# A transformer layer on eight cores: the first output product of the second attention stands among the last turns of the projection

**Profiler page.** The page is one execution under the profiler, slowest core; times in us unless marked ns, Lnnn a source line. Parts: engine busy times, 40 slices in busy tenths (PEclk is TensorE's granted clock), DMA queues, the critical chain, the costliest instruction groups (busy, mean ns, idle before and its releaser), DMA issues. The chain is left out here.

```text
span 627.6 us, 15741 instructions; the slowest of 8 cores (621.7 to 627.6 us)
## 1 busy us (share of the span) xinstructions
PE 528.8 (84%) x6254; PEld 325.5 (52%) x6254; DVE 465.9 (74%) x845; ACT 419.0 (67%) x823; POOL 294.0 (47%) x381
## 2 busy tenths in 40 slices
PE   3258998998899878787778999998869899999965
PEld 2102232333233333553345888986437888989844
DVE  4597889998999014675986789886985389997375
ACT  2502788797888862445782798998784388889641
POOL 4120444555455531522870565654780165655163
PEclk9755799999999998697995899999996899999998
DMA  4485101000000009203254000001165000000610
GB/s 116 151 144 145 65 7 37 3 1 3 2 3 7 2 1 332 71 2 65 55 111 95 2 3 3 4 5 42 38 116 102 3 2 4 2 5 2 194 76 18
DMA packets 28282, 32.02 MB, mean 51 GB/s; under 512 B 6317, under 2 KB 23863, under 8 KB 27455
## 3 DMA queue, kind: packets, MB, share of 16 engines
q1 hardware_dynamic: 28209, 31.01, 19.9%
HBM read 21.63 MB, written 1.84 MB: 37 GB/s over the span
## 5 line engine op out<-in xcount | busy, mean ns | idle before, releaser
L912 ACT ACTIVATE aa_prob<-aa_psS 128x512 f32<-128x512 f32 x256 | 139.6, 596 | 55.9 <-PE aa_psS L1027 54.1
L930 DVE TENSOR_REDUCE aa_mx<-aa_psM 128x2 f32<-128x1024 f32 x128 | 148.4, 1218 | 16.3 <-PE aa_psM L1034 15.5
L1817 POOL TENSOR_TENSOR tb_lo<-tb_full,tb_hi 128x512 f16<-128x512 f32 x64 | 73.9, 1157 | 78.1 <-ACT tb_full L1762 77.5
L1762 ACT ACTIVATE tb_hi<-b_psS 128x512 f16<-128x512 f32 x144 | 87.9, 610 | 29.0 <-PE b_psS L1652 23.6
L1337 DVE TENSOR_REDUCE tb_nm<-b_psM 128x1 f32<-128x512 f32 (+7 forms) x128 | 91.8, 751 | 14.8 <-PE b_psM L1314 13.7
L1034 PE MATMUL aa_psM<-aa_k,aa_q 48*128 48x512 bf16 x256 | 77.4, 432 | 23.7 <-DVE aa_mx L930 12.2
L1651 PE MATMUL b_psS<-tb_qa,tb_ka 128*128 128x128 f16 x576 | 89.1, 222 | 2.7 <-ACT tb_full L1762 0.6
L870 POOL TENSOR_TENSOR aa_prob<-aa_prob,aa_near 128x256 f32<-128x256 f32 x64 | 46.7, 730 | 93.4 <-ACT aa_prob L912 93.3
L1652 PE MATMUL b_psS<-tb_qb,tb_kb 94*128 94x128 f16 x576 | 88.8, 222 | 0.0
L1762 ACT ACTIVATE tb_full<-b_psS 128x512 f32<-128x512 f32 x144 | 88.0, 611 | 0.0
L1027 PE MATMUL aa_psS<-aa_q,aa_k 51*128 51x512 bf16 x256 | 81.6, 397 | 4.2 <-DMA aa_q<-aa_mT 4.2
(11 more groups left out here) (253 smaller groups left out, 1072.1 us busy)
## 6 DMA issues: line engine op xcount, KB each, us to landing
tw<-in_tw_dram SPq DMA_DIRECT2D x2, 2048.0 KB, 12.5
perm<-in_perm_dram SPq DMA_DIRECT2D x1, 2048.0 KB, 11.7
tb_kb<-tb_ka SPq DMA_DIRECT2D x8, 256.0 KB, 4.7
tb_ka<-tb_ka SPq DMA_DIRECT2D x8, 256.0 KB, 4.2
tb_qa<-in_tw_dram SPq DMA_DIRECT2D x1, 2048.0 KB, 9.6
tb_ka<-in_tw_dram SPq DMA_DIRECT2D x1, 2048.0 KB, 17.1
parts<-pa_parts SPq DMA_DIRECT2D x6, 256.0 KB, 2.4
tb_qb<-tb_qa SPq DMA_DIRECT2D x6, 256.0 KB, 3.5
```

The lines of the kernel that those rows point to most:

```text
L912: nc.scalar.activation(prob[:, kb % 4, h, half * 512:half * 512 + 512], psS[(at * 4 + 2 * half + h) % 3][:], ACT.Exp).then_inc(exp_done, 1)
L930: v.tensor_reduce(mx[:, tile % 2, :, tile // 2], psM[which][:].rearrange("p (h q) -> p h q", h=2), AX.X, ALU.max, negate=True).then_inc(us ...
L1762: a.activation(to[:, r, :], psS[(par + u) % 2][:], ACT.Exp).then_inc(s["exp_done"], 1)
L1817: p.tensor_tensor(lo[:, r, :], full[:, r, :], hi[:, r, :], ALU.subtract).then_inc(s["lo_pool"], 1)
```

**Timings so far.**

- time, median of 3 runs: 629.62 us (628.93 to 630.44)
- the profiled execution: 629.45 us, span of its slowest core (core 7) 627.6 us
- spans of the eight cores: 621.7 to 627.6 us
- TensorE matmul (PE) busy: 528.8 us, 84%
- VectorE (DVE) busy: 465.9 us, 74%
- ScalarE (ACT) busy: 419.0 us, 67%
- GpSimd (POOL) busy: 294.0 us, 47%
- second half: first projection tile, first maxima tile, first exponential: 432, 470.93, 499.12 us

**Task.**

```python
q = l2norm(xn @ Wq) * q_scale;  k, v = split(x @ Wkv);  k = l2norm(k) * k_scale
k, v = concat(null_k, k), concat(null_v, v)
sim = q @ k.T * 8 + slopes * -abs(j - i)        # causal
out = softmax(sim) @ v                          # 16 heads, 1024 tokens
x = x + concat_heads(out) @ Wout                # Wout: 1024 x 128
```

**Patch.** Steps 0 to 5 of the output product (step i transposes tile i and multiplies tile i-1) are called in `project_b`, between the last turns; steps 6, 7 and 8 follow one maxima tile each in `attend_b`. The transposes have one bank, `psO0`; the product goes to `psO1` and `psS1`. The product lags the transposes by one step, not two. ScalarE's copies 0 to 5 stand in `project_b`, copies 6 and 7 behind the load of its table for the exponential. VectorE's two additions stand ahead of the second head's maxima, not behind them.

```diff
+OUT_AT_ONCE = 6
...
 (project_b, TensorE)
+        def out_step(i):
+            if last_out:
+                if i == 0:
+                    pe.wait_ge(s["v_lo"], NT - 1)
+                if i == 1:
+                    pe.wait_ge(s["v_lo"], NT)
+                last_out.step(pe, i)
+
         for i in range(NT + 1):
             for j in range(3):
                 if i >= 2 and j < 2:
                     turn(i - 2, j)
+                if i == NT and j == 0:
+                    out_step(1)
                 if i + 1 < NT:
                     project_tile(nc, t, pe, hf, i + 1, j)
+            if i == NT - 1:
+                out_step(0)
         max_scores_b(nc, t, pe, hf, 0, 0)
+        out_step(2)
         turn(NT - 1, 1)
+        out_step(3)
         turn(NT - 1, 0)
+        out_step(4)
         max_scores_b(nc, t, pe, hf, 0, 1)
         max_scores_b(nc, t, pe, hf, 0, 2)
+        if last_out:
+            pe.wait_ge(s["ka_done"], NT)
+        out_step(5)
...
 (project_b, ScalarE)
+            if last_out and i == NT:
+                last_out.copy(act, 1)
...
+            if last_out and i == NT + 1:
+                last_out.copy(act, 2)
+                last_out.copy(act, 3)
             if i >= 2 and i != NT:
                 take_turned(i - 2, 0)
+            if last_out and i in (NT - 1, NT + 1):
+                last_out.copy(act, 0 if i < NT else 4)
             if i >= NT:
                 copy_query_rows(i - 2)
+        if last_out:
+            last_out.copy(act, 5)
...
 (attend_b, TensorE)
-    OUT_STEPS = (0, 1, 5, 4, 0, 0, 0)
-                if last_out:
-
-                    pe.wait_ge(s["out_copied"], NT)
+            if last_out and n == 0 and u == 1:
+                pe.wait_ge(s["out_added"], 2)
...
-        step = 0
-        for (h, k), n in zip(first, OUT_STEPS):
+        step = OUT_AT_ONCE
+        for h, k in first:
             if (h, k) == (0, USES - 1):
                 other_null_scores_b(nc, t, pe, hf)
             max_scores_b(nc, t, pe, hf, h, k)
-            if last_out:
-                if n and step == 0:
-
-                    pe.wait_ge(s["qa_done"], NT)
-                    pe.wait_ge(s["ka_done"], NT)
-                    pe.wait_ge(s["v_lo"], NT)
-                for i in range(step, step + n):
-                    last_out.step(pe, i)
-                step += n
+            if last_out and step <= NT:
+                last_out.step(pe, step)
+                step += 1
...
 (attend_b, ScalarE)
         if last_out:
-            for i in range(NULL_AT):
+            for i in range(OUT_AT_ONCE, NT):
                 last_out.copy(act, i)
         exp_null(0)
-        if last_out:
-            for i in range(NULL_AT, NT):
-                last_out.copy(act, i)
...
 (attend_b, VectorE)
             take_max_b(nc, t, dve, hf, h, k)
-        if last_out:
-            for i in range(2):
-                last_out.add(dve, i)
+            if last_out and (h, k) == (0, USES - 1):
+                for i in range(2):
+                    last_out.add(dve, i)
...
-                project_b(nc, block, t, d, hf)
-                attend_b(nc, block, t, hf, OutB(nc, t, 0, 0, [t["psO0"][:], t["psO1"][:]]) if hf else None)
+                last_out = OutB(nc, t, 0, 0, [t["psO0"]], [t["psO1"][:], t["psS1"][:]], 1) if hf else None
+                project_b(nc, block, t, d, hf, last_out)
+                attend_b(nc, block, t, hf, last_out)
```

More of the change, by code:

```diff
@@ L1375, in project_tile, with project_b @@
       .then_inc(s["proj"], 1)
-def project_b(nc, block, t, d, hf):
+def project_b(nc, block, t, d, hf, last_out):
     s, last = t["sems_b"][hf], t["sems_b"][0] if hf else None
@@ L1620, in attend_b @@
     first = [(0, k) for k in range(FIRST, USES)] + [(1, k) for u in sorted(EARLY) for k in EARLY[u]]
-    OUT_STEPS = (0, 1, 5, 4, 0, 0, 0)
-    NULL_AT = 4
     @block.tensor
@@ L1853, with __init__ @@
 class OutB:
-    def __init__(self, nc, t, hf, before, psX):
-        self.nc, self.t, self.s, self.hf, self.psX = nc, t, t["sems_b"][1], hf, psX
+    def __init__(self, nc, t, hf, before, psT, psX, lag):
+        self.nc, self.t, self.s, self.hf, self.psT, self.psX, self.lag = nc, t, t["sems_b"][1], hf, psT, psX, lag
         self.tiles = before * NT
-        self.psT = [t["psS0"], t["psS1"]]
     def step(self, pe, i):
@@ L1866, in step @@
         if i < NT:
-            if i >= 2:
-                pe.wait_ge(s["out_copied"], self.tiles + i - 1)
+            if i >= len(self.psT):
+                pe.wait_ge(s["out_copied"], self.tiles + i - len(self.psT) + 1)
             for j in range(C):
-                ins = m.transpose(self.psT[i % 2][:, j * P:(j + 1) * P], t["o_b"][:, i, j * P:(j + 1) * P],
+                ins = m.transpose(self.psT[i % len(self.psT)][:, j * P:(j + 1) * P], t["o_b"][:, i, j * P:(j + 1) * P],
                                   t["identf"][:])
             ins.then_inc(s["turned_out"], 1)
-        if i >= OUT_LAG:
-            k = i - OUT_LAG
+        if i >= self.lag:
+            k = i - self.lag
             pe.wait_ge(s["out_copied"], self.tiles + k + 1)
@@ L1887, in copy @@
             act.wait_ge(self.s["out_ready"], self.tiles + i - OUT_RING + 1)
-        self.nc.scalar.activation(self.t["oT"][:, i % OUT_RING, :], self.psT[i % 2][:], ACT.Copy)\
+        self.nc.scalar.activation(self.t["oT"][:, i % OUT_RING, :], self.psT[i % len(self.psT)][:], ACT.Copy)\
             .then_inc(self.s["out_copied"], 1)
@@ L1974, in attention_b @@
             for hf in range(2):
-                project_b(nc, block, t, d, hf)
-                attend_b(nc, block, t, hf, OutB(nc, t, 0, 0, [t["psO0"][:], t["psO1"][:]]) if hf else None)
+                last_out = OutB(nc, t, 0, 0, [t["psO0"]], [t["psO1"][:], t["psS1"][:]], 1) if hf else None
+                project_b(nc, block, t, d, hf, last_out)
+                attend_b(nc, block, t, hf, last_out)
             banks = [t["psM0"][:, i * 512:(i + 1) * 512] for i in range(2)]
-            out_b(nc, block, t, d, OutB(nc, t, 1, 1, banks))
+            out_b(nc, block, t, d, OutB(nc, t, 1, 1, [t["psS0"], t["psS1"]], banks, OUT_LAG))
 SMALL = {"wproj": ("proj", [P, D], None), "bproj": ("x", [P, D], [P, D]), "gw1": ("gate", [P, D], None),
```

**Predicted.** TensorE's program order was taken to set the pace where the change acts. From 13.8 us of product, 4 us for staying steps, 2 for the tail and 1.3 for additions left 6.5: 629.6 - 6.5 = 623.1 us, between 620.3 and 626.6.

**After the run.** Run time went down by 0.81%.

The changed kernel took 624.23 us (median of 4 runs, 623.48 to 625.01), the kernel before 629.27 us beside it (4 runs, 628.59 to 630.44): a ratio of 0.9919, with a 95% interval of 0.9901 to 0.9937. It is 5.0 us, or 0.8%, faster. Some executions ran several per cent longer on one die; all ratios here compare the others, so a ratio can differ in its last digit from the quotient of the medians beside it.

A forecast was written before the change was run, and what follows sets the result against it.

The forecast's parts named there:

- 13.8 us of the product stand ahead of the heads, and 4 us of them stay: Ahead of the second attention's heads: exponentials wait 13.8 us for the product; three steps staying between maxima tiles cost 4 us.
- ScalarE's table load, feared for one of them: Among the three steps staying between maxima tiles: one must wait until ScalarE has loaded its table; within their 4 us.
- The tail of the projection grows by 2 us: Projection's tail: with one transpose bank each step waits for ScalarE's previous copy; last query turn and maxima tile 2 us later.
- The way to the other side, five stalls for a round trip over ScalarE: Projection's tail: five steps each stall TensorE 1.5 us or more; 631 us; chance of slower by over 0.2%: 0.03.
- The additions cost 1.3 us on VectorE: Ahead of the second head's maxima on VectorE: the two additions now stand there and take 1.3 us off the gain.
- The sum, 6.5 us at the first exponential: Ahead of the heads: 13.8 - 4 - 2 - 1.3 leaves a gain of 6.5 us.
- The heads shift as a whole, and all of the 6.5 us arrives at the end: Heads and end stage: TensorE and ScalarE chain shifts whole, nothing else waits a fixed time; all 6.5 us reaches the end.

**Why the prediction was right, and where it was off.**

The prediction was 623.1 us with a range of 620.3 to 626.6; 624.2 us were measured. The direction and the cause were right. The change made the kernel faster because six of the nine steps of the first output product left a stretch in which everything waits for TensorE, and went where TensorE had been idling or where it cost less to have them. With all the rest of the change in place and only the steps left where they had been, the kernel took 628.6 us against 629.5; so the move is worth about 4.3 of the 5.0 us. Point by point (times in the trace are of the slowest core of each kernel; the table load is the one by ScalarE ahead of the second half's projection):

- *13.8 us of the product stand ahead of the heads, and 4 us of them stay.* The three steps that stayed took 1.34, 1.33 and 0.98 us, 3.65 in all. ScalarE's table load, feared for one of them, held that step's copy back by some 0.3 us (it began at 479.71 us, its transposes had ended at 479.42), but the copy was wanted only at 481.09 us, and nothing waited.
- *The tail of the projection grows by 2 us.* It grew by 1.9 us: the maxima tile behind the last turn stands 44.7 us after the table load, against 42.7 us. But only five of the six moved steps lie ahead of that tile. The sixth stands behind it, in front of the heads, and costs 1.33 us more, for which the prediction has no term.
- *The way to the other side, five stalls for a round trip over ScalarE.* None happened: no transpose and no matmul of the moved steps has idle time before it. Each copy (0.6 us) ran while TensorE did the matmuls of the tile before and a turn.
- *The additions cost 1.3 us on VectorE.* This term was too large. They ran from 487.21 to 488.49 us, while TensorE was still writing the tile that VectorE was to reduce next (it ended at 488.35 us), so they pushed nothing back by more than 0.1 us. (That tile ran at half clock; at full clock, with its 0.66 us from the kernel before, they would have cost some 0.5 us, an estimate.) Their new place probably shortens the heads: the change without its move had its heads in 84.02 us instead of 84.91, though its lag and banks were changed as well.
- *The sum, 6.5 us at the first exponential.* It was 6.95 us (67.05 to 60.10 us after the table load, medians of eight cores), and 5.5 us against a second execution of the same code up to there, in which the clock fell on fewer cores of the kernel before. So 6.5 is of the right size, but it is near by luck, as parts that aren't in it cancel. Between the slowest cores the difference is 7.1 us. The product gives 13.8 - 3.65 - 1.33 - 1.9 = 6.9 of it. The clock stayed at 1.00 in the tail where it had been 0.50, and the maxima tiles ahead of the null scores took 1.94 us instead of 4.07: 2.1 us won. The second head's first maxima tile came 0.7 us behind the turn of the maxima, as it had to wait for VectorE's reading of the null scores, which the product had covered: 0.6 us lost. And behind that the clock was at half where it had been full, and the way to the first exponential took 4.49 us instead of 3.14: 1.35 us lost. The first maxima tile took 1.13 us (487.22 to 488.35) where it had taken 0.66 (495.98 to 496.64), and the scores of the first unit were issued 0.11 us apart instead of 0.06.
- *The heads shift as a whole, and all of the 6.5 us arrives at the end.* This step failed. The granted clock doesn't shift with the work. The heads took 85.31 us instead of 84.91, though with a full clock at their start they took 84.0: that was so on all cores of the change without its move, and on the three cores of eight on which seven spare matmuls among the null scores had kept the clock up in the changed kernel. The half clock cost 1.3 us there. The last stage took 44.71 us instead of 43.59, nearly all of it in the last 32 matmuls (6.52 against 5.47 us), where the clock was at half for longer. With spare matmuls that keep the clock up ahead of those 32, both kernels took 3.84 us for them, and the last stage had the same median in both, 42.0 us.

The reverse, that the whole gain was the clock's, is ruled out: with spare matmuls in the tail and the product left in its place, the clock stayed at 1.00 where it had been 0.56 and 0.78, and the kernel took 630.6 us against 629.5. The full clock won back about 3.3 us there, less than the spare matmuls cost.

What stays open is what exactly lets the clock fall around the first head's start. On the cores of the changed kernel it falls between 1.1 us ahead of the end of the null scores and 2.1 us behind it and rises again 6.7 to 10.1 us later, and seven spare matmuls among them kept it up on three cores of eight.

**What to carry to other kernels.**

Work that everything waits for is worth moving into the idle gaps of an earlier stage, even if it lengthens that stage: 13.8 us ahead of the heads became 5.0 us there and 1.9 us in the tail. Price the moved step by the copies between its parts; here each found room behind a turn or another tile, so one bank was enough. Don't carry a gain to the end of the kernel unchanged where TensorE idles for some microseconds on the way: look at the granted clock in the stages behind, since a stage that starts at another moment can meet the half clock elsewhere, which here took 1.1 us in the last 32 matmuls and 1.3 us in the heads. And compare more than one execution of a stage in which the clock falls on some cores only: the same code had its first exponential 67.05 us after the table load in one and 65.62 us in another (medians of eight cores).

**What the runs showed of the hardware.**

The null scores of the other seven heads are 112 matmuls of two columns. In the changed kernel they fill 2.80 us on seven cores, one every 25.0 ns; on core 5 they fill 2.88 us (483.65 to 486.53 us), since the clock falls 1.1 us ahead of their end and their starts are 27 ns apart from there. TensorE counts as busy all that time. On the seven other cores the clock falls 0.2 to 2.1 us behind their end, and on five cores of the kernel before within 0.5 us of it. The Trainium skill, page "TensorE: Matmul & The Clock Gate", section "Wait — 56ns, not 53.3ns?", says that start to start never drops below about 25 ns however few columns a matmul has; the trace agrees, with 2.80 us over 112, or 25.0 ns.

Four float32 transposes of 128x128 took 0.44 us of TensorE's time from start to start, and four float32 matmuls of the same size 0.95 us with the identity and 0.90 us with the weights, all at full clock. A transpose and a matmul with the identity move the same numbers here, at twice the price for the matmul.

Cores of one execution can differ in the clock at the same place of the program. With spare matmuls among the null scores three cores kept 1.00 around the first head's start and five fell to 0.50. The five were 2.0 us behind at the end of the heads; 0.7 to 1.0 us of that was there before the clock fell. In the kernel before, the three cores without a half clock behind the null scores had their first exponential 65.3 to 65.6 us after the table load, the others 67.05 to 69.07 us; the last steps of the product took 4.45 us on the former and 5.9 to 6.1 us on the latter.

How long a kernel of eight cores spends at half clock is no constant of its code. The same 32 matmuls, behind about 4 us of idling, took 5.4 to 5.5 us on the cores of the kernel before and 6.3 to 6.7 us on seven of the eight cores of the changed one, and 3.8 us in both with the clock held up by spare matmuls ahead of them.
